# Top layers one and two on split fp32r products, with half 0 inside the last step

### What does this kernel compute?

```python
e = jnp.stack([tbl_f[ids[:, f]] for f in range(32)], axis=1)    # (1024, 32, 32); 32 tables
x0 = prev = e
for W in (L0_rec_filter_0, L0_rec_filter_1):                     # CIN, 128 maps each
    z = einsum('bhd,bmd->bhmd', x0, prev).reshape(b, h * m, d)
    prev = relu(einsum('bpd,pn->bnd', z, W[0]))
    outs.append(prev)
z = sum(concatenate(outs, axis=1), axis=-1)                      # (1024, 256)
h = concatenate([z, dense_ctx], axis=1)                          # (1024, 272)
h = maximum(h @ W_top1 + b_top1, 0)                              # (1024, 512)
h = maximum(h @ W_top2 + b_top2, 0)                              # (1024, 256)
y = h @ W_top3                                                   # (1024, 1)
```

### What was edited?

Weights and inputs of top layers one and two are split in a high part (a copy that rounds to fp32r) and a low part (the rest), and each product becomes three fp32r products; the dense context is one product, in which high and low parts and the bias stand on separate rows (a row of ones carries the bias). The parts are put into buffers that are free by then. The splits of weights stand in step 62, those of the features in steps 62 and 63. The features of half 0 and of tiles 4 to 6 are turned in step 63 in place of behind it. Layers one and two of half 0 both stand inside step 64. Layer one of half 1 is cut in two, its part with first-layer features and dense context ahead of layer three of half 0, and its part with second-layer features behind the turn of tile 7. ScalarE makes the high parts of the hidden layer, VectorE the low parts. Cut to its core (declarations, semaphores and the loads' signatures are left out):

```diff
+        wt1_h, wt1_l = rot[:, 0, 0:2, :], rot[:, 0, 2:4, :]
+        wt2_h, wt2_l = (rot[:, 1, 2 * n:2 * n + 2, :].rearrange("p a b -> p (a b)").rearrange("p (c n) -> p c n", n=H2)
+                        for n in range(2))
+        feat1_h, feat1_l = (pair_lo[:, 2 * n:2 * n + 2, :].rearrange("p a b -> p (a b)") for n in range(2))
+        dense_hl, wt1d_hl = pair_hi[:, 0:2, :].rearrange("p a b -> p (a b)"), pair_hi[:, 2, :]
+        feat2_h = (last_hl[:, 0, :], w1_h[:].rearrange("p a n -> p (a n)"))
+        feat2_l = (last_hl[:, 1, :], w1_l[:].rearrange("p a n -> p (a n)"))
+        h1_h, h1_l = (w[:, 0:F // 2, :].rearrange("p f n -> p (f n)").rearrange("p (c b) -> p c b", c=4)
+                      for w in (w2_h, w2_l))
...
-        FEATURES = (5, 7)
-        TOP = ((0, 1, 4, 5), (2, 3, 6, 7))
+        FEATURES = (4, 5)
+        TOP, TOP2, TOP3 = ((0, 1, 7, 4), (4, 7, 2, 6)), (0, 1), (3, 5)
...
+            sp.wait_ge(top_cleared, 2)
+            for n in range(3):
+                sp.dma_start(wt1d_sb[F * n:F * n + DENSE + 1, :], wt1d).then_inc(top_in, 16)
+                sp.dma_start(dense_sb[F * n:F * n + DENSE, :], dense).then_inc(top_in, 16)
...
+                if (i, q) == (62, 7):
+                    subtract(wt1_sb[:], wt1_h, wt1_l, 1)
+                if (i, q) == (62, 10):
+                    subtract(wt2_sb[:], wt2_h, wt2_l, 2)
+                if (i, q) == (63, 7):
+                    subtract(feat1[:], feat1_h, feat1_l, 5)
...
+                if (i, q) == (62, 4):
+                    act.wait_ge(top_in, 128)
+                    act.wait_ge(paired, 4 * BLOCKS)
+                    act.wait_ge(pair_used, 3 * BLOCKS)
+                    act.activation(wt1_h, wt1_sb[:], ACT.Copy).then_inc(split_hi, 1)
+                if (i, q) == (62, 7):
+                    act.activation(wt2_h, wt2_sb[:], ACT.Copy).then_inc(split_hi, 1)
+                if (i, q) == (62, 10):
+                    act.activation(wt1d_hl, wt1d_sb[:], ACT.Copy).then_inc(split_hi, 1)
+                if (i, q) == (62, 12):
+                    act.activation(dense_hl, dense_sb[:], ACT.Copy).then_inc(split_hi, 1)
+                if (i, q) == (63, 4):
+                    act.wait_ge(folded1, TILES)
+                    act.activation(feat1_h, feat1[:], ACT.Copy).then_inc(split_hi, 1)
+                if (i, q) == (63, 8):
+                    act.wait_ge(rows_turned, 1)
+                    act.activation(feat2_h[0], bank[:, FEATURES[0], :], ACT.Copy).then_inc(feat2_hi, 1)
+                if (i, q) == (63, 14):
+                    act.wait_ge(rows_turned, 2)
+                    act.activation(feat2_h[1][:, 0:3 * P], bank[:, FEATURES[1], 0:3 * P], ACT.Copy).then_inc(feat2_hi, 1)
...
+            act.wait_ge(bias_in, 32)
+            for n in range(4):
+                act.wait_ge(h1_made, n + 1)
+                act.activation(h1_h[:, n, :], bank[:, TOP[0][n], :], ACT.Relu).then_inc(h1_hi, 1)
             act.wait_ge(scaled_summed, DQ * BLOCKS)
+            for n in range(2):
+                act.wait_ge(h2_made[0], n + 1)
+                act.activation(h2[:, n, 0:COLS], bank[:, TOP2[n], :], ACT.Relu, bias=b2_sb[:, n:n + 1]).then_inc(h2_act, 1)
+            act.wait_ge(rows_turned, 3)
+            act.activation(feat2_h[1][:, LAST], bank[:, FEATURES[1], LAST], ACT.Copy).then_inc(feat2_hi, 1)
             for n in range(4):
...
+                act.wait_ge(h1_made, 4 + n + 1)
+                act.activation(h1_h[:, n, :], bank[:, TOP[1][n], :], ACT.Relu).then_inc(h1_hi, 1)
+            act.wait_ge(y_made, 1)
+            act.activation(y_row[:, 0:COLS], bank[0:1, TOP3[0], :], ACT.Copy).then_inc(y_copied, 1)
+            act.wait_ge(h2_made[1], 1)
+            act.activation(h2[:, 0, COLS:B], bank[:, TOP2[0], :], ACT.Relu, bias=b2_sb[:, 0:1]).then_inc(h2_act, 1)
...
+            dve.memset(wt1d_sb[:], 0.0).then_inc(top_cleared, 1)
+            dve.memset(dense_sb[:], 1.0).then_inc(top_cleared, 1)
...
+            def hidden_low(half, n):
+
+                dve.wait_ge(h1_hi, 4 * half + n + 1)
+                dve.scalar_tensor_tensor(h1_l[:, n, :], bank[:, TOP[half][n], :], 0.0, h1_h[:, n, :].bitcast(F32),
+                                         ALU.max, ALU.subtract).then_inc(h1_lo, 1)
+
+            def dense_low(raw, hi, first, count):
+
+                rows = slice(first, first + DENSE + 1)
+                dve.wait_ge(split_hi, count)
+                dve.tensor_tensor(hi[rows, :], raw[rows, :], hi[rows, :].bitcast(F32), ALU.subtract).then_inc(dense_lo, 1)
+
+            def features_low(half, cols, count):
+
+                dve.wait_ge(feat2_hi, count)
+                dve.tensor_tensor(feat2_l[half][:, cols], bank[:, FEATURES[half], cols], feat2_h[half][:, cols].bitcast(F32),
+                                  ALU.subtract).then_inc(feat2_lo, 1)
...
+                    if i == 64 and q in (3, 5, 7, 9):
+                        hidden_low(0, (q - 3) // 2)
+                    if (i, q) == (62, 13):
+                        dense_low(wt1d_sb, wt1d_hl, 2 * F, 3)
+                    if (i, q) == (63, 3):
+                        dense_low(dense_sb, dense_hl, F, 4)
+                    if (i, q) == (63, 10):
+                        features_low(0, slice(0, COLS), 1)
+                    if (i, q) == (63, 15):
+                        features_low(1, slice(0, 3 * P), 2)
...
+            features_low(1, LAST, 3)
             for n in range(4):
...
+                hidden_low(1, n)
+            dve.wait_ge(bias_in, 32)
+            dve.wait_ge(h2_made[1], 2)
+            dve.tensor_scalar(h2[:, 1, COLS:B], bank[:, TOP2[1], :], b2_sb[:, 1:2], 0.0, ALU.add, ALU.max).then_inc(h2_dve, 1)
+            dve.wait_ge(y_made, 2)
+            dve.tensor_copy(y_row[:, COLS:B], bank[0:1, TOP3[1], :]).then_inc(y_copied, 1)
...
-            def turn_features(half):
-
-                pe.wait_ge(folded2, 4 * half + 4)
-                for t in range(4):
-                    mm = pe.matmul(bank[:, FEATURES[half], P * t:P * t + P], feat2_rows[:, 4 * half + t, :],
+            def turn_features(half, tiles):
+
+                pe.wait_ge(folded2, tiles[-1] + 1)
+                for t in tiles:
+                    mm = pe.matmul(bank[:, FEATURES[half], P * (t % 4):P * (t % 4) + P], feat2_rows[:, t, :],
                                    ident[:], start=True, stop=True)
                 mm.then_inc(rows_turned, 1)
 
-            def mlp_first(half, n):
+            def mlp_first_own(half, n):
 
                 cols, m = slice(COLS * half, COLS * half + COLS), slice(P * n, P * n + P)
                 acc = bank[:, TOP[half][n], :]
-                if n == 0:
-                    pe.wait_ge(feat2_ready, half + 1)
-                pe.matmul(acc, wt1_sb[:, 0, m], feat1[:, cols], start=True, stop=False)
-                pe.matmul(acc, wt1_sb[:, 1, m], feat2[:, cols], start=False, stop=False)
-                pe.matmul(acc, wt1d_sb[:, m], dense_sb[:, cols], start=False, stop=True).then_inc(top_made, 1)
-
-            def mlp_second(half):
-
-                pe.wait_ge((top_act, top_dve)[half], 4)
-                for n in range(2):
-                    acc = bank[:, TOP[half][n], :]
-                    for c in range(4):
-                        mm = pe.matmul(acc, wt2_sb[:, c, P * n:P * n + P], h1[:, c, COLS * half:COLS * half + COLS],
-                                       start=(c == 0), stop=(c == 3))
-                    mm.then_inc(top_made, 1)
+                if half:
+                    pe.wait_ge(h1_lo, (4, 3, 4, 4)[n])
+                    pe.wait_ge(chained, GROUP * (QUARTERS * (BLOCKS - 1) + (0, 0, 13, 15)[n]))
+                else:
+                    pe.wait_ge(group_scaled, GROUPS * DQ * BLOCKS)
+                    pe.wait_ge(split_hi, 5)
+                    pe.wait_ge(split_lo, 3)
+                    pe.wait_ge(dense_lo, 2)
+                    if n == 3:
+                        pe.wait_ge(feat2_hi, 1)
+                        pe.wait_ge(feat2_lo, 1)
+                split_product(acc, wt1_h[:, 0, m], wt1_l[:, 0, m], feat1_h[:, cols], feat1_l[:, cols], True, False)
+                pe.matmul(acc, wt1d_hl[:, m], dense_hl[:, cols], start=False, stop=False)
+
+            def mlp_first_second(half, n):
+
+                m, acc = slice(P * n, P * n + P), bank[:, TOP[half][n], :]
+                pe.wait_ge(feat2_hi, (1, 3)[half])
+                pe.wait_ge(feat2_lo, (1, 3)[half])
+                split_product(acc, wt1_h[:, 1, m], wt1_l[:, 1, m], feat2_h[half], feat2_l[half], False, True
+                              ).then_inc(h1_made, 1)
+
+            def mlp_second(half, n, c):
+
+                m, acc = slice(P * n, P * n + P), bank[:, TOP2[n], :]
+                pe.wait_ge(h1_hi, 4 * half + c + 1)
+                pe.wait_ge(h1_lo, 4 * half + c + 1)
+                if half:
+                    pe.wait_ge(h2_act, 2)
```

(129 more changed lines are left out.)

### What does the profiler show before the change?

One profiled execution on the slowest core, in us unless ns is written; L12 is line 12 of the kernel. 1 busy time (PEld: TensorE's weight loads), 2 busy tenths in 40 slices (PEclk: granted clock), 3 DMA queues, 4 the chain that ended last, 5 costly groups with the idle time before them and its releaser, 6 DMA issues.

```text
span 1712.2 us, 30025 instructions
## 1 busy us (share of the span) xinstructions
PE 1635.8 (96%) x7080; PEld 1329.3 (78%) x7080; DVE 1509.2 (88%) x4726; ACT 1356.3 (79%) x4470; POOL 1322.1 (77%) x1068
## 2 busy tenths in 40 slices
PE   0579999999999999999999999999999999999998
PEld 0468888888888888888888888888888888888863
DVE  0679999999999999999999999999999989988874
ACT  1458888888888888888888888888888888888850
POOL 7778888888888988888878888888888766666530
PEclk9989999999999999999999999999999999999999
DMA  3666776776677677766776776676777766676430
GB/s 107 168 134 156 159 157 147 159 166 147 149 162 165 130 162 162 162 136 156 163 157 142 159 166 145 151 162 135 160 160 163 162 134 157 155 158 130 91 70 0
DMA packets 131736, 248.53 MB, mean 145 GB/s; under 512 B 24193, under 2 KB 53121, under 8 KB 131490
## 3 DMA queue, kind: packets, MB, share of 16 engines
q0 software_dynamic: 45056, 138.44, 44.6%
q1 hardware_dynamic: 86034, 108.63, 20.4%
q10 hardware_dynamic: 528, 0.39, 0.1%
HBM read 100.57 MB, written 12.59 MB: 66 GB/s over the span
## 4 chain that ended last, share of the span: by engine, by line
PE 94%; POOL 3%; DVE 2%; issue 1%; DMA 0%; ACT 0%; ACTq 0%; DVEq 0%; POOLq 0%
PE bank L735 30%; PE bank L737 30%; PE bank L736 30%; POOL rows L282 2%; PE bank L755 1%; PE bank L821 1%; DVE chain L638 1%; PE bank L813 0%; DVE halves L650 0%; PE bank L811 0%; PE bank L812 0%; DVE pair_z L592 0%; POOL pair_lo L294 0%; DVE w_l L556 0%; PE bank L829 0%
## 5 line engine op out<-in xcount | busy, mean ns | idle before, releaser
L468 ACT ACTIVATE work<-bank,x_rows 128x128 f32<-128x128 f32 x4064 | 1148.8, 390 | 244.2 <-PE bank L737 230.4
L638 DVE SCALAR_TENSOR_TENSOR chain<-bank,x_rows,chain 128x128 f32<-128x128 f32 x3072 | 848.5, 344 | 68.1 <-PE bank L737 59.1
L735 PE MATMUL bank<-w_h,cur_h 128*128 128x512 f32 x2048 | 800.6, 391 | 14.2 <-DVE chain L638 8.3
L737 PE MATMUL bank<-w_l,cur_h 128*128 128x512 f32 x2048 | 798.2, 390 | 0.0
L736 PE MATMUL bank<-w_h,cur_l 128*128 128x512 f32 x2048 | 798.1, 390 | 0.0
L735 PEld LDWEIGHTS bank<-w_h,cur_h 128*128 128x128 f32 x2048 | 385.4, 188 | 102.5 <-DVE chain L638 11.0
L737 PEld LDWEIGHTS bank<-w_l,cur_h 128*128 128x128 f32 x2048 | 385.2, 188 | 80.3
L736 PEld LDWEIGHTS bank<-w_h,cur_l 128*128 128x128 f32 x2048 | 385.6, 188 | 79.5
L350 POOL TENSOR_TENSOR scaled_sum<-work 128x512 f32<-128x512 f32 x256 | 340.0, 1328 | 73.7 <-ACT work L468 69.2
L294 POOL TENSOR_TENSOR pair_lo<-pair_z,pair_hi 128x1024 fp32r<-128x1024 f32 x124 | 315.9, 2548 | 72.9 <-DVE chain L638 71.6
L638 DVE SCALAR_TENSOR_TENSOR chain<-bank,x_rows,scaled_sum 128x128 f32<-128x128 f32 x1024 | 287.4, 344 | 57.1 <-PE bank L737 50.1
(11 more groups left out here) (61 smaller groups left out, 610.4 us busy)
## 6 DMA issues: line engine op xcount, KB each, us to landing
work<-work POOLq DMA_DIRECT2D x256, 512.0 KB, 5.0
rot<-turned SPq DMA_DIRECT2D x256, 256.0 KB, 5.2
base<-turned SPq DMA_DIRECT2D x63, 256.0 KB, 4.7
last_hl<-turned SPq DMA_DIRECT2D x128, 64.0 KB, 4.4
turned<-columns SPq DMA_DIRECT2D x248, 32.0 KB
rows<-tbl,ids_now POOLq DMA_INDIRECT x256
turned<-columns SPq DMA_DIRECT2D x256, 16.0 KB
work<-w SPq DMA_DIRECT2D x1, 2048.0 KB, 11.4
```

What stands on the lines that cost most here:

```text
L468: mul = act.activation(scaled[:, d, g, N * j:N * j + N], bank[:, U_SCALED[q], N * j:N * j + N], ACT.Copy, scale=x_rows[:, r % 8, f, d:d + 1])
L638: dve.scalar_tensor_tensor(chain[:, d, j, :], bank[:, U_CHAINED[GROUPS * d + g], N * j:N * j + N], x_rows[:, slot % 8, GROUP * (GROUPS + g ...
L735: pe.matmul(acc, wh, hi, start=start, stop=False)
L737: return pe.matmul(acc, wh, lo, start=False, stop=stop)
```

### What were the times without the change?

| | |
|---|---|
| time, median of 3 (lowest to highest) | 1713.99 us (1712.83 to 1714.29) |
| profiled execution, its own time / its span | 1714.45 us / 1712.2 us |
| TensorE matmul busy | 1635.8 us (96%) |
| TensorE weight load busy | 1329.3 us (78%) |
| VectorE busy | 1509.2 us (88%) |
| ScalarE busy | 1356.3 us (79%) |
| GpSimd busy | 1322.1 us (77%) |
| chain that ended last | PE 94%, POOL 3%, DVE 2%, issue 1% |

### What was expected?

TensorE was taken to set the pace until the last step, with products and activations following each other behind it. Tail -17.0, last step -3.0, steps 62 and 63 +3.5 gave -16.5 us: 1714.0 to 1697.5 us, range 1693.0 to 1702.0.

### Did it help?

The edit saved 0.87% of the run time.

The changed kernel takes 1698.87 us (median of six runs, 1698.05 to 1699.94), the kernel before 1713.87 us in the same comparison: a ratio of 0.9913, 95% interval 0.9903 to 0.9923, 15.0 us less. The profiled execution took 1699.94 us, with a span of 1698.1 us.

What follows compares the result with a forecast made beforehand.

Steps and rivals of the forecast that it cites:

- The price of a product: Top layers on TensorE: plain fp32 0.86 us, plain dense 1.05, fp32r 0.23, split of three 0.69.
- The tail: Last chain's end to last copy's end: 31.0 us before, 14.0 after, so 17.0 us less.
- the step that counted one product of layer one: In the tail: one first-layer product 0.7 us, ScalarE's high part 0.7, four VectorE low parts 2.9, two products 1.4.
- 0.6 us behind the last sum of features: In the tail, after sums and folding: TensorE still busy with layer three of half 0 for 0.6 us.
- The last step: Step 64: half 0 asks 23 us of TensorE, about 24 of VectorE, in place of 27.8; 3 us less.
- Steps 62 and 63: Turns (2 us on TensorE) and splits on ScalarE, VectorE and GpSimd, where TensorE has no slack: 3.5 us more.
- The way to slower: Tail: clock at half doubles 13 us of TensorE work; with 5 us of split stalls, 1715.5 us; slower 0.02.

### Why was the prediction right, and where its sum was off?

The main cause of the 15.0 us (1713.87 before, 1698.87 after): TensorE has less to do in the top layers, whose products follow each other to the end of the kernel, and part of the rest has moved into the last step. The cheaper products are about two thirds of it. With them alone, in the order of before, the kernel took 1704.23 us and was 9.6 us faster; with the new order alone, in plain fp32, it took 1709.15 us and was 4 us faster (5.5 by the medians). The two nearly add up. Microseconds of a change are here the ratio to the kernel before, run beside it, times 1713.87. Stretches are read from one trace each, and those that begin "in step 62" begin at a chain step of VectorE ahead of the splits.

- **The price of a product was right, and one product carries more than half of it.** The prediction set 0.23 us for an fp32r product, 0.69 for a split one, 0.86 for a plain fp32 one and 1.05 for the plain dense one. In the trace after, 12 split products take 8.46 us, 0.70 each. The dense product is where this pays: 1.05 us became 0.23, as high parts, low parts and bias stand on rows of one product, while three products of 0.23 save only 0.17 on 0.86. With the dense product alone put back in fp32 the kernel took 1707.63 us, 8.7 us more by the ratios and 7.8 in the traces from step 62 to the end of the last copy.
- **The tail was mis-sized, by 3.9 us: 14.0 predicted, 17.9 measured**, from the end of the last chain to the end of the last copy. Most of the miss is the step that counted one product of layer one, then ScalarE's high part, four low parts on VectorE and two products, 5.7 us in all. TensorE has 12 split products of its own in that stretch, four of layer one and eight of layer two, and they took 8.5 us without a gap: 2.8 us missing. VectorE's low parts were done 4.1 us ahead of them (1688.81 and 1692.91). With eight of their 36 matmuls left out the tail fell by their whole price, 1.8 us. A second microsecond came ahead of it: TensorE, busy with layer one of half 1 and layer three of half 0, was to be free 0.6 us behind the last sum of features (1681.53), and was free only 1.65 us behind it (1683.18).
- **The last step was under-estimated.** From its first chain's start to its last chain's end step 64 went from 27.0 to 22.2 us, 4.8 less; the prediction had 3. It set TensorE's work at 23 us and VectorE's at about 24, from 27.8 before, which would give 3.8 and not 3. Both are full, as it said, but VectorE's work was set too high: in the 22.2 us TensorE is busy 22.12 and VectorE 21.74. Layer two of half 0 is almost free in there: put back behind the step, the last chain ended only 0.5 us sooner and the tail was 4.5 us longer.
- **Steps 62 and 63 cost what was said, 3.5 us against 3.4 measured** (from step 62 to the first chain of step 64, from 39.4 to 42.8 us), but not as said. The prediction charged 2 us of turns on TensorE, which it said had no slack, and the rest to the splits. In the trace VectorE is the full engine: its busy time in that stretch went from 34.85 of 39.41 to 41.44 of 42.82 us, TensorE's idle time grew from 0.9 to 2.0 us, and in one place TensorE waits 1.43 us for a chain step. VectorE pays for low parts of its own (0.73 and 1.75 us for the dense operands, 0.68 and 0.55 for the features) and for GpSimd's: two sums took 2.42 and 1.94 us in place of 0.68 while GpSimd subtracted the weights' high parts. With those subtractions left out both took 0.68 and the stretch was 2.3 us shorter in the trace; the median of four executions, 1697.97 us, is too near 1698.87 to confirm that.
- **The way to slower did not come.** It was a granted clock at half in the tail, for the gaps between short products; it stayed at 1.00. With the new order in plain fp32 the clock did fall, to 0.53 for 7.2 us of the traced execution, but there TensorE was busy without a gap.

The two errors, 3.9 us too little in the tail and 1.9 too much in the steps ahead of it, partly cancelled: 16.5 us less was forecast, 15.0 came (14.5 in the traces from step 62 on), and the time lay inside the range. That they had opposite signs was luck.

### What carries over to other kernels?

Where a kernel ends in a chain of dependent layers, sum up TensorE's own products behind the last dependence beside the chain of dependences, and take the longer; a stream of helpers on other engines is only the answer if it is longer than that. A short contraction is the best one to split by rows: three blocks of 17 rows fit side by side in one product of 128 rows, so the split costs no extra product. Work put into a step should go to the part of it in which the engine waits for others: with layer two of half 0 in the second half of the last step the last chain ended 0.5 us later and the tail was 4.5 us shorter, while an extra 1 us on each of the four groups of layer one, in the first half, was paid in full (3.8 us). Where VectorE is nearly full, count what GpSimd reads and adds at the same time as part of VectorE's own work.

### What did the runs show of the hardware?

- VectorE's tensor_tensor with both inputs in SBUF, 0.68 us alone, was held during a GpSimd subtraction: one begun at 1615.87 ended at 1618.29, 0.56 us behind the end of GpSimd's (1617.73); another ended at 1623.25, 0.56 us behind 1622.69. Four chain steps that began at 1620.28, while GpSimd's second subtraction ran, took 1.11 us as elsewhere; they read one operand from PSUM. The Trainium skill, page "SBUF — State Buffer", section "Who interferes with whom", says that a VectorE instruction with two SBUF inputs contends with a GpSimd instruction that reads SBUF, and that the later one blocks; this trace agrees, and 0.68 us with the subtraction left out bears it out. The kernel before has the same hold in its running sum (two inputs in SBUF, 0.68 us at the shortest): in the timeline 31 of 56 took over 1.2 us, and each of these ended within 0.03 us of 0.56 us behind a GpSimd sum that it overlapped. One such place, where GpSimd's sum ends at 814.95 and VectorE's at 815.51:

```profile
813.61 1.34 POOL L398 TENSOR_TENSOR run<-run,cur 128x512 f32<-128x512 f32 x1
...
813.69 1.82 DVE L672 SCALAR_TENSOR_TENSOR run<-out,run 128x512 f32<-128x512 f32 x1
```

- The plain fp32 product takes 0.86 us and the fp32r one 0.23, 3.7 times less. The Trainium skill, page "FP8 and Floating Point Precision", section "TensorE Precision Notes", states that true fp32 takes four passes through the array; the rows are near that. The plain product of 16 rows took 1.05 us, no less than one of 128 rows, and the first fp32r product behind it 0.43.
- The granted clock fell while TensorE was busy without a gap: in the new order with plain fp32 products it was busy 11.60 of 11.60 us at 1.00 (2.4 GHz), and then 7.20 of 7.20 us at 0.53 (nearly all at 1.2 GHz), in a row of fp32 products of layer one, the dense rows and layer three. It was back at 1.00 behind them. Four of ten executions show a lower mean clock; one of them was traced. What sets it off was not tried.
